# Ten opening loads regrouped into five in an eight-core attention and expert kernel

## What was changed

On the host the arrays are laid out anew. `first` holds, for each core, four blocks of 128 rows of 512 floats: context chunk c beside chunk c of the key weights (two blocks), and chunk c of the query weights beside tile c of x (two blocks). The value weights are one array of 128 rows of 512 floats. In SBUF the tiles lie in the same way, and the operands of TensorE are slices of them. The six weight loads of SyncE and the four loads of ScalarE, 128 KB each with rows of 1 KB, become three loads on SyncE and two on ScalarE, 256 KB each with rows of 2 KB. The loads behind them on both engines keep their order and move up. The waits follow: `keys_a` waits for one semaphore per chunk, `fold_a` and the statistics of x share one per chunk.

```diff
...
-def build_program(nc, x_in, ctx_t, mask, opening, packed, rows, bias_q, bias_e, bias_o, bias_f, spline_w, spline_s,
+def build_program(nc, first, mask, values, packed, rows, bias_q, bias_e, bias_o, bias_f, spline_w, spline_s,
         def sb(name, shape, dt=F32):
...
-        FIRST = sb("first_weights", [P, 3, C, 256])
-        wk0, wq0, wv0 = (FIRST[:, k] for k in range(3))
+        CONTEXT_KEYS, QUERIES_X = sb("context_and_keys", [P, C, 2, 256]), sb("queries_and_x", [P, C, 2, 256])
+        wk0, wq0, wv0 = CONTEXT_KEYS[:, :, 1, :], QUERIES_X[:, :, 0, :], sb("first_values", [P, C, 256])
-        XIN = sb("x_loaded", [P, T, 256])
-        CT = sb("ctx_columns", [P, C, 256])
+        XIN, CT = QUERIES_X[:, :, 1, :], CONTEXT_KEYS[:, :, 0, :]
...
-        x_loaded, ctx_loaded, mask_loaded = per_tile("x_loaded"), [sem(f"ctx_loaded{c}") for c in range(C)], sem("mask_loaded")
-        wk0_in, wq0_in = ([sem(f"{n}_in{c}") for c in range(C)] for n in ("wk0", "wq0"))
+        ctx_wk0_in, wq0_x_in = ([sem(f"{n}_in{c}") for c in range(C)] for n in ("ctx_wk0", "wq0_x"))
+        mask_loaded = sem("mask_loaded")
...
-            for k, arrived in enumerate((wk0_in, wq0_in)):
-                for c in range(C):
-                    sp.dma_start(FIRST[:, k, c, :], opening[k, c]).then_inc(arrived[c], 16)
-            for c in range(C):
-                sp.dma_start(FIRST[:, 2, c, :], opening[2, c]).then_inc(wv0_in, 16)
+            sp.dma_start(CONTEXT_KEYS[:, 0].rearrange("p a o -> p (a o)"), first[0, 0]).then_inc(ctx_wk0_in[0], 16)
+            sp.dma_start(QUERIES_X[:, 0].rearrange("p a o -> p (a o)"), first[0, 2]).then_inc(wq0_x_in[0], 16)
+            sp.dma_start(wv0.rearrange("p c o -> p (c o)"), values).then_inc(wv0_in, 16)
             sp.dma_start(ROW[:, :], rows.partition_broadcast(P)).then_inc(rows_in, 16)
             load_packed("wk", c_keys_in)
             load_packed("depth_gate", small_in)
...
             def keys_a():
                 for c in range(C):
-                    pe.wait_ge(ctx_loaded[c], 16)
-                    pe.wait_ge(wk0_in[c], 16)
+                    pe.wait_ge(ctx_wk0_in[c], 16)
                         last = mm(PS[0][:, a, 0:256], wk0[:, c, a * P:(a + 1) * P], CT[:, c, :], c == 0, c == C - 1)
...
             def fold_a():
                 for c in range(C):
-                    pe.wait_ge(wq0_in[c], 16)
+                    pe.wait_ge(wq0_x_in[c], 16)
                         last = mm(PS[1][:, a, 0:256], wq0[:, c, a * P:(a + 1) * P], K0[:, c, :], c == 0, c == C - 1)
...
             def values_a():
-                pe.wait_ge(wv0_in, 32)
+                pe.wait_ge(wv0_in, 16)
                     last = rows_of(halves(0, 0)[:, a, :], CT[:, :, a * P:(a + 1) * P], wv0)
...
-            for c in range(C):
-                act.dma_start(CT[:, c, :], ctx_t[0, c * P:(c + 1) * P, :]).then_inc(ctx_loaded[c], 16)
-            for t in range(T):
-                act.dma_start(XIN[:, t, :], x_in[0, t * P:(t + 1) * P, :]).then_inc(x_loaded[t], 16)
+            act.dma_start(CONTEXT_KEYS[:, 1].rearrange("p a o -> p (a o)"), first[0, 1]).then_inc(ctx_wk0_in[1], 16)
+            act.dma_start(QUERIES_X[:, 1].rearrange("p a o -> p (a o)"), first[0, 3]).then_inc(wq0_x_in[1], 16)
             nc.scalar.preload_act_table(ACT.Exp)
             act.dma_start(MASK[:, :, :], mask[0].rearrange("p (t k) -> p t k", t=T)).then_inc(mask_loaded, 16)
...
             def a_stats(t):
-                dve.wait_ge(x_loaded[t], 16)
+                dve.wait_ge(wq0_x_in[t], 16)
             def a_norm(t):
...
-        "opening": np.stack([m.reshape(C, P, 256) for m in (a["L0_xattn_Wk"].T, a["L0_xattn_Wq"], a["L0_xattn_Wv"].T)]),
+        "values": chunks(a["L0_xattn_Wv"].T),
-    per_core = {"x_in": a["x"], "ctx_t": np.ascontiguousarray(a["ctx_1024"].transpose(0, 2, 1)), 
+    context = a["ctx_1024"].transpose(0, 2, 1).reshape(B, C, P, S)
+    keys, queries = (np.broadcast_to(m.reshape(C, P, D), (B, C, P, D)) for m in (a["L0_xattn_Wk"].T, a["L0_xattn_Wq"]))
+    first = np.concatenate([np.concatenate([context, keys], 3), np.concatenate([queries, a["x"].reshape(B, T, P, D)], 3)], 1)
+    per_core = {"first": np.ascontiguousarray(first),
```

## What the kernel has to compute

```python
x = x + tanh(g_xattn[0]) * L0_xattn(layernorm(x), ctx_1024, mask, Wq, Wk, Wv)
x = x + tanh(g_ffn[0])   * L0_ffn(layernorm(x), ...)          # 4 experts, 256 -> 512 -> 256
x = x + tanh(g_xattn[1]) * L1_xattn(layernorm(x), ctx_1024, ...)  # 8 heads, then a KAN layer
x = x + tanh(g_ffn[1])   * L1_ffn(layernorm(x), ...)          # head-gated attention, 16 experts

def L0_xattn(h1, h2, mask, Wq, Wk, Wv):      # per core: h1, h2 are 256 x 256, float32
    Q, K, V = h1 @ Wq.T, h2 @ Wk.T, h2 @ Wv.T
    E = where(mask == 0, -1e10, Q @ K.T)
    return softmax(E / 16) @ V
```

## Baseline

| what | value |
|---|---|
| median of 3 runs (lowest to highest) | 162.94 us (162.84 to 163.64) |
| the profiled execution's own time | 162.8 us |
| its span, slowest core (core 4) | 161.1 us |
| spans of cores 0 to 3 | 158.3, 159.7, 159.5, 158.2 us |
| spans of cores 4 to 7 | 161.1, 160.9, 159.2, 157.8 us |
| granted clock of the cores | 0.997 to 1.000 |
| PE busy (share of the span) | 148.4 us (92%) |
| DVE, ACT, POOL busy | 104.8, 64.4, 15.6 us |
| DMA moved | 18.19 MB |

### One profiled run, no edit

How to read it: one execution, slowest core, us unless ns; L and a number is a source line. 1 busy time by engine, 2 the same in 40 slices (tenths; PEclk the granted TensorE clock), 3 DMA queues, 4 the chain that set the end, 5 groups by cost and what they waited for, 6 DMA issues and landing times.

```text
span 161.1 us, 2633 instructions; the slowest of 8 cores (157.8 to 161.1 us)
## 1 busy us (share of the span) xinstructions
PE 148.4 (92%) x884; PEld 122.0 (76%) x884; DVE 104.8 (65%) x326; ACT 64.4 (40%) x205; POOL 15.6 (10%) x28
## 2 busy tenths in 40 slices
PE   6879999999999987879999999999979999999991
PEld 6658899979977863447886877468758999998870
DVE  0073575127848596898779995878354585768993
ACT  3015133953565354894057003047136150472020
POOL 8120110001000010100110001000001051310000
PEclk9999999999999999999999999999999999999999
DMA  5899999999580699300000000211200011020001
GB/s 139 222 288 293 207 313 345 343 350 344 202 244 12 136 289 240 120 0 0 6 0 0 0 0 0 80 30 67 40 1 0 6 33 33 7 62 0 0 0 65
DMA packets 6436, 18.19 MB, mean 113 GB/s; under 512 B 772, under 2 KB 2968, under 8 KB 6040
## 3 DMA queue, kind: packets, MB, share of 16 engines
q1 hardware_dynamic: 5512, 16.73, 34.9%
q10 hardware_dynamic: 720, 0.79, 1.8%
q0 software_dynamic: 192, 0.52, 1.2%
HBM read 17.25 MB, written 0.79 MB: 112 GB/s over the span
## 4 chain that ended last, share of the span: by engine, by line
PE 73%; DMA 11%; ACT 6%; DVE 4%; issue 3%; SPq 1%; ACTq 1%; DVEq 0%; POOL 0%
PE psum L528 67%; DMA room_late_tile<-rel_rows 4%; DMA x_loaded<-in_x_in 4%; DMA rel_rows<-room_late_tile 3%; PE psum L688 2%; PE psum L553 2%; ACT room_late_tile L1047 1%; ACT room_probs_tile L977 1%; DVE probs_columns_tile L1292 1%; SPq L469 1%; PE psum L787 1%; ACT room_late_tile L1059 1%; PE psum L806 1%; ACTq L1073 1%; ACT room_late_tile L1043 0%
## 5 line engine op out<-in xcount | busy, mean ns | idle before, releaser
L528 PE MATMUL psum<-normed_columns_tile,w_slot 128*128 128x128 f32 x256 | 30.9, 276 | 0.0
L528 PEld LDWEIGHTS psum<-normed_columns_tile,w_slot 128*128 128x128 f32 x256 | 30.2, 192 | 0.8 <-issue 0.5
L528 PE MATMUL psum<-w_slot,hidden_columns_tile 128*128 128x256 f32 x128 | 29.7, 381 | 0.3 <-issue 0.2
L528 PEld LDWEIGHTS psum<-w_slot,hidden_columns_tile 128*128 128x128 f32 x128 | 23.4, 190 | 4.4 <-issue 1.7
L955 ACT ACTIVATE hidden_columns_tile<-psum,packed_weights 128x128 f32<-128x128 f32 x64 | 17.9, 378 | 12.7 <-PE psum L528 12.6
L499 POOL TENSOR_TENSOR rstd_tile<-rstd_tile,minus_half 128x1 f32<-128x1 f32 (+1 forms) x12 | 6.9, 578 | 98.6 <-DVE rstd_tile L1114 98.6
L1457 DVE SCALAR_TENSOR_TENSOR residual_rows_tile<-psum,gates_tile,residual_rows_tile 128x256 f32<-128x256 f32 x30 | 13.8, 482 | 2.5 <-PE psum L528 1.8
L528 PE MATMUL psum<-spline_weights,room_late_tile 128*128 128x256 f32 x64 | 14.4, 381 | 0.0
L528 PEld LDWEIGHTS psum<-spline_weights,room_late_tile 128*128 128x128 f32 x64 | 12.0, 190 | 2.2 <-issue 0.6
L528 PE MATMUL psum<-packed_weights,normed_columns_tile 128*128 128x512 f32 (+3 forms) x40 | 10.8, 398 | 0.1
L977 ACT ACTIVATE room_probs_tile<-psum,neg_max_tile 128x256 f32<-128x256 f32 x16 | 7.4, 470 | 5.7 <-DVE neg_max_tile L1285 5.7
(11 more groups left out here) (181 smaller groups left out, 222.8 us busy)
## 6 DMA issues: line engine op xcount, KB each, us to landing
w_slot<-in_units SPq DMA_DIRECT2D x16, 512.0 KB, 10.4
packed_weights<-in_packed SPq DMA_DIRECT2D x1, 2711.5 KB, 26.0
spline_weights<-in_spline_w SPq DMA_DIRECT2D x2, 1024.0 KB, 21.9
first_weights<-in_opening SPq DMA_DIRECT2D x6, 128.0 KB, 5.8
packed_weights<-in_packed SPq DMA_DIRECT2D x1, 512.0 KB, 9.1
rel_rows<-room_late_tile SPq DMA_DIRECT2D x2, 256.0 KB, 2.1
bias_rows<-in_rows SPq DMA_DIRECT2D x1, 328.5 KB, 8.2
ctx_columns<-in_ctx_t ACTq DMA_DIRECT2D x2, 128.0 KB, 2.9
```

The costliest lines, as they stand in the source:

```text
L528: return pe.matmul(o, a, b, start=start, stop=stop)
```

## Forecast, written ahead of the run

The prediction took the slowest core, core 4, to be bound by x's arrival in the first 11 us. Scores at 9.6 instead of 10.83 us gave 1.2 us, counted as 1.1 because of core 5: 161.8 us, range 160.7 to 162.9.

## On the chip

Change in run time: +0.50%.

The changed kernel takes 164.14 us (median of 20 runs) against 162.97 us before (20 runs on the same chip): a ratio of 1.0050 with a 95% interval of 1.0032 to 1.0068. It is slower by half a per cent.

What follows compares the result with a forecast made beforehand.

Steps and rivals of the forecast that it cites:

- the start of the keys: Opening, first key products: waiting for 256 KB on each engine instead of 128 KB starts them 0.2 to 0.3 us later.
- x and the query weights there before 6.5 us: Opening loads: as second load of each engine, with half as many loads ahead, both should arrive before 6.5 us.
- The estimate of 9.6 us for the first scores: End of the opening, core 4: scores start near 9.6 us instead of 10.83, a gain of 1.2 us.
- That the gain or loss at the scores reaches the end: Behind the scores: TensorE nearly without idle time, later weights issued earlier, so core 4's gain reaches its end; 1.1 us counted.
- The strongest way to the other side: Opening: 256 KB loads deliver first keys over 1.5 us later, other loads compete with x; no gain at scores, about 163.3 us.
- The chance of a loss over 0.5%: Whole kernel: slower by over 0.5% got 0.08, against 0.62 for faster by over 0.5% and 0.30 for within 0.5%.

## Looking back

### Why the prediction was wrong

**The forecast** was 161.8 us, a gain of 1.1 us on the slowest core from x and the query weights arriving sooner. Measured was a loss: 164.14 against 162.97 us.

**The step that failed: the start of the keys.** The prediction allowed the first keys 0.2 to 0.3 us for waiting on 256 KB in each queue, because before the change the second chunks had come without a visible wait. On four cores this held or cost less (keys at 4.17 to 4.52 us). On the other four, one of each pair of neighbours, the first keys started at 6.06 to 6.82 us: 1.9 to 2.6 us late. The time is that of the slowest core, so the four good cores count for nothing.

The first product needs 256 KB in both kernels. Before, these were one load of 128 KB on each queue, ahead of all others. Now they are one load of 256 KB on SyncE's queue, beside the second chunk on ScalarE's, with query weights and x issued 0.4 us behind, and the kernel waits until all of a load is there. By 4 us the late core 2 had received 422 KB and its neighbour 678 KB, where before no core was outside 459 to 559 KB; when the first load of core 2 landed at 6.71 us, about 986 KB had come in.

**The main cause, shown:** the way the first four blocks are loaded, as four loads of 256 KB in place of eight of 128 KB. With the new memory layout and the single load of value weights kept, and only the four blocks loaded again as eight loads of 128 KB in the old order, the ratio to the kernel before was 0.9981 (0.9958 to 1.0004). With the four loads kept at 256 KB and only their rows cut to 1 KB it was 1.0054 (1.0025 to 1.0083), and with all later loads held back until the keys had landed 1.0124. So neither the row length alone nor the earlier issue of the later loads is it.

Size alone is not proven either. With each block loaded as two loads of 128 KB by upper and lower 64 partitions, in rows of 2 KB, no core started its keys after 4.57 us, yet the ratio was 1.0055 (1.0024 to 1.0086). There the second chunk made five cores wait, for up to 1.18 us, and each load took its queue 560 ns or more to issue; that this accounts for the loss is argued and not shown. In both kernels with loads of 128 KB the two queues also served the first chunk before the second, and the one without a loss had rows of 1 KB. Size, order and row length were not taken apart, and no run held back the query weights and x alone.

**A second step that failed: x and the query weights there before 6.5 us.** This was the whole source of the forecast gain, and x came no sooner than before: core by core between 0.05 us sooner and 0.99 us later. In the kernel before, VectorE could begin on x at 5.84 to 8.00 us (7.73 on core 4); in the changed kernel at 6.48 to 7.12 us on the early cores and 7.68 to 8.60 us on the late ones. Core 4 shows 7.73 us before and 7.68 after:

```profile
7.73 0.43 DVE L1107 BATCH_NORM_STATS2 bn_stats_tile<-x_loaded 128x6 f32<-128x256 f32 x1 [6.51 <-DMA x_loaded<-in_x_in]
```

```profile
7.68 0.43 DVE L1101 BATCH_NORM_STATS2 bn_stats_tile<-queries_and_x 128x6 f32<-128x256 f32 x1 [6.46 <-DMA queries_and_x<-in_first]
```

On the early cores 0 and 3 the fold still waited 0.37 and 0.30 us for the query weights and began at 7.14 and 6.50 us, against 6.71 and 6.54 before. The estimate of 9.6 us for the first scores was met by one core of eight; the early cores start them at 9.58 to 10.32 us, where the three best cores of the kernel before started at 9.35 to 9.89.

**A term that was left out: TensorE ran slowly after the wait.** On the late core 2 a product of the keys took 634 ns and a weight load 337 ns, against 379 and 190 ns on core 3, after TensorE had stood idle for 2.37 us. Its eight products took 3.78 us, where core 4 before the change took 2.60. From there the 3.2 us at the scores of the slowest core add up: 6.75 - 4.18 = 2.57 us from the later start, 3.78 - 2.60 = 1.18 us from longer products, and 0.53 us given back, since the time from the keys' end to the scores fell from 4.05 to 3.52 us. On core 2 the slow products went on through the fold, 3.03 us against 2.02 on core 6, which is why core 2 and not core 6, with its still later keys, was the slowest. With twelve in place of six products of the identity ahead of the keys, core 6, whose loads landed as late, ran its keys in 2.04 us and reached the first scores 1.5 us earlier.

The profile's granted clock was 1.00, the level of 2.4 GHz, through all of this; only the durations show it. The Trainium skill, "TensorE: Matmul & The Clock Gate", Part 1, says that the engine's clock has a lower level of 1.2 GHz, its default when idle. The direction agrees with core 2, where weight loads took 337 / 190 = 1.8 times as long. But the wait alone does not decide it: with the later loads held back one core ran its keys in 2.53 us after 2.31 us of idling, and on the early cores 5 and 7 of the changed kernel, and on core 5 before it, the first products of the keys took over 600 ns with no long wait ahead of them.

**That the gain or loss at the scores reaches the end** held nearly one for one within the changed kernel: from the first scores to the end of the span took 148.4 to 149.0 us on all eight cores. But the slowest core before, core 4, took 161.1 - 10.83 = 150.3 us for it, and its neighbour core 5 150.5, against 148.4 to 149.0 on the other six; core 2 had started its scores later still, at 11.10 us, and ended at 159.5. So what made cores 4 and 5 the slowest lay behind the scores and not in the wait for x, and this the prediction had not seen. A part of the reason lies at 111 us, where the relative scores are written to memory and read back. The view by tile of the kernel before, core 4, and of the changed kernel, core 2 (us from issue to landing, least/median/most):

```profile
L458 SPq DMA_DIRECT2D rel_rows<-room_late_tile x2: 330/332/333, 100.8 to 111.1; - x2
...
DMA to landing us min/median/max: 2.0/2.4/3.9
```

```profile
L455 SPq DMA_DIRECT2D rel_rows<-room_late_tile x2: 330/331/332, 104.0 to 114.0; - x2
...
DMA to landing us min/median/max: 2.0/2.4/2.5
```

On cores 4 and 5 before, which issued these transfers within 0.4 us of each other (each counted from its core's first instruction), the longest took 3.9 and 3.8 us and TensorE then waited 1.0 and 1.1 us for what depends on them, about half of the 2 us that these cores took longer; on pairs that the change had drawn 1.9 us or more apart, the longest was 2.5 to 2.8 us. With the eight loads put back, neighbours issued them within 0.6 us of each other again, and the longest took 2.9 to 3.5 us. That hides part of the loss: the slowest core's first scores moved by 14.05 - 10.83 = 3.2 us, its remaining time by 148.5 - 150.3 = -1.7 us (rounded), and its span by 1.5 us. That the neighbour's transfer is what slows them is read from the traces only; no run took it away.

**The strongest way to the other side, as the prediction put it,** was keys over 1.5 us late and a time of 163.3 us, with no gain at the first scores. The late keys are what happened. The chance of a loss over 0.5% was set at 0.08, and the price was too low: the first scores of the slowest core were put no later than before, and they came 3.2 us later.

**What stays open:** why one core of each pair is served ahead of the other. The Trainium skill, "HBM Reference", Specifications, says that two neighbouring cores share one memory's bandwidth; the traces agree that pairs are the unit, since each of the four pairs had exactly one late core, but the shares by 4 us, 422 and 678 KB, were far from equal. Unevenness also appeared in one pair of four with loads of 128 KB (323 and 561 KB), without harm. Open too is why the same products run fast on one core and slowly on another after the same wait.

### What to carry to other kernels

Before merging loads at the start of a kernel, ask what has to land before the first instruction can run, and what else is under way with it. Here the first product needed 256 KB in both kernels, but as one of four large loads that ran together it was complete on core 2 only after about 986 KB had come in. Price this at the poorest share of any core, not the mean: one core of a pair had 422 KB when its neighbour had 678. Saved issues and longer rows are worth little if the first consumer then waits for a whole large load; keep the first loads small and in the order of use. When a wait ahead of TensorE grows, look at the durations of the products behind it too. And before a gain is forecast from a wait on the slowest core, check that this wait is what makes it the slowest: subtract the start of the stage from the span of each core, as 150.3 against 148.4 us here.

### What the runs showed of the hardware that was not expected

- In the changed kernel and in each run with first loads of 256 KB, one core of each pair of neighbours got the loads for its keys 3.2 to 4.1 us after issue and the other 4.7 to 6.2 us, whatever the row length. Which core it was changed between runs. Over all executions, the spans of neighbours differed by 2.6 us in the median with these loads, 1.9 us with rows of 1 KB, 0.5 us with eight loads of 128 KB in the old order, and 1.0 to 1.1 us in the kernel before.
- The granted clock of the profile stood at 1.00 while the same product took 634 ns on one core and 379 ns on another. After a pause of about 0.5 us it was 379 ns where the products ahead of the pause had already become fast (274 ns), and 634 ns where they had not (421 ns). That is no rule: on one core with products of 421 ns ahead and a pause of 2.31 us, the first products of the keys took 379 ns and later ones 634.
- Loads of 64 partitions in rows of 2 KB took the queues 560 ns or more each to issue, loads of 128 partitions in rows of 1 KB, the same number of bytes, some 380 to 460 ns.
